# Requests for the first feed-forward matrix, one piece at a time along the attention loop

## The edit

GpSimd asks for the same eight pieces in the same order, with other waits between them: two at the end of the first stage, one behind each of steps 4, 7, 12, 15, 18 and 21 of the loop. The requests for the second matrix stay where they were, behind step 28 and behind the last output projection.

```diff
+        def load_wfc(k):
+            dst = wfcA[:, 4096 * k:4096 * (k + 1)] if k < 4 else wfcB[:, 4096 * (k - 4):4096 * (k - 3)]
+            gp.dma_start(out=dst, in_=wfcT[128 * k:128 * (k + 1), :]).then_inc(s_wfc, 16)
+
         gp.wait_ge(s_V, NT)
-        for k in range(4):
-            gp.dma_start(out=wfcA[:, 4096 * k:4096 * (k + 1)],
-                         in_=wfcT[128 * k:128 * (k + 1), :]).then_inc(s_wfc, 16)
+        load_wfc(0)
+        load_wfc(1)
+        gp.wait_ge(s_PV, 4)
+        load_wfc(2)
+        gp.wait_ge(s_PV, 7)
+        load_wfc(3)
+        gp.wait_ge(s_PV, 12)
+        load_wfc(4)
+        gp.wait_ge(s_PV, 15)
+        load_wfc(5)
+        gp.wait_ge(s_PV, 18)
+        load_wfc(6)
+        gp.wait_ge(s_PV, 21)
+        load_wfc(7)
...
-        gp.wait_ge(s_PV, 12)
-        for k in range(4, 7):
-            gp.dma_start(out=wfcB[:, 4096 * (k - 4):4096 * (k - 3)],
-                         in_=wfcT[128 * k:128 * (k + 1), :]).then_inc(s_wfc, 16)
-        gp.wait_ge(s_PV, 20)
-        gp.dma_start(out=wfcB[:, 4096 * 3:4096 * 4], in_=wfcT[128 * 7:128 * 8, :]
-                     ).then_inc(s_wfc, 16)
         gp.wait_ge(s_PV, 28)
```

## What the kernel has to compute

```python
n = layernorm(x)
g, v = heads(n @ Wg.T + bg), heads(n @ Wv.T + bv)
corr = cosine(g_i, g_j) where i-128 <= j <= i, else 0      # per head
corr = (corr + 1) / 2
denom = mean_j(corr) + 0.5
fitness = 1 / (denom * sum_i(1 / denom))
attn = softmax(corr * fitness[:, None], over the band)
x2 = x + concat_heads(attn @ v) @ Wo.T + bo
h = square(relu(layernorm(x2) @ W_fc.T))                   # 1024 -> 4096
y = h @ W_proj.T                                           # 4096 -> 1024
mem, spikes = 0, 0
for _ in range(5):
    mem = 0.9 * mem + y - (mem > 1)
    spikes += mem > 1
out = x2 + spikes / 5
```

## The kernel as it stood

| what | value |
|---|---|
| median of 3 runs | 809.93 us (809.88 to 811.19) |
| the profiled execution | 810.84 us |
| span of the slowest core in the profile | 809.6 us (cores 806.0 to 809.6) |
| TensorE matmul busy | 729.6 us, 90% |
| VectorE busy | 476.3 us, 59% |
| ScalarE busy | 278.6 us, 34% |
| wfcA pieces x4, from issue to landing (median) | 23.2 us |
| wfcB pieces x4, from issue to landing (median) | 17.2 us |
| x2 stores x16, from issue to landing (median) | 8.8 us |

### One profiled run, no edit

The page is one execution under the profiler, slowest core; times in us unless marked ns, Lnnn a source line. Parts: engine busy times, 40 slices in busy tenths (PEclk is TensorE's granted clock), DMA queues, the critical chain, the costliest instruction groups (busy, mean ns, idle before and its releaser), DMA issues.

```text
span 809.6 us, 12734 instructions; the slowest of 8 cores (806.0 to 809.6 us)
## 1 busy us (share of the span) xinstructions
PE 729.6 (90%) x4292; PEld 344.3 (43%) x4292; DVE 476.3 (59%) x730; ACT 278.6 (34%) x466; POOL 43.7 (5%) x37
## 2 busy tenths in 40 slices
PE   2677989887899589998999999999999999999996
PEld 1233444433455255544444444444444444444442
DVE  1478888872698488855325664335654256633357
ACT  3235555533787487733310023300033100233000
POOL 1112122121000000000000000000000000000000
PEclk9789999998999799999999999999999999999998
DMA  9899456331979865999941230023210012300031
GB/s 169 126 191 223 105 113 121 55 78 33 175 172 164 210 126 194 168 229 209 191 127 53 65 91 2 1 66 90 67 40 0 2 52 74 83 0 1 14 91 52
DMA packets 62657, 81.46 MB, mean 101 GB/s; under 512 B 36609, under 2 KB 40833, under 8 KB 61570
## 3 DMA queue, kind: packets, MB, share of 16 engines
q1 hardware_dynamic: 52082, 57.58, 26.6%
q0 software_dynamic: 10512, 23.07, 19.7%
HBM read 75.39 MB, written 19.92 MB: 118 GB/s over the span
## 4 chain that ended last, share of the span: by engine, by line
PE 65%; DVE 11%; issue 9%; DMA 6%; ACT 5%; SPq 2%; DVEq 1%; ACTq 0%; POOL 0%; POOLq 0%
PE ps L585 27%; PE ps L609 26%; PE ps L634 3%; DMA wg_sb<-wgT 3%; ACT e L945 3%; DMA x2d<-x 3%; PE ps L452 2%; DVE ssq L724 2%; DVE prod L714 2%; PE ps L474 2%; DVE st L674 1%; DVE cnt L846 1%; PE ps L553 1%; PE psT L433 1%; SPq L315 1%
## 5 line engine op out<-in xcount | busy, mean ns | idle before, releaser
L951 ACT ACTIVATE frb<-ps 128x512 f32<-128x512 f32 x128 | 76.6, 598 | 312.8 <-PE ps L585 298.1
L771 DVE TENSOR_TENSOR hA<-frb 128x512 bf16<-128x512 f32 x96 | 64.8, 691 | 78.0 <-ACT frb L951 78.0
L846 DVE SCALAR_TENSOR_TENSOR cnt<-ps,cnt 128x512 bf16<-128x512 f32 x128 | 88.6, 692 | 15.8 <-DVE cnt L841 5.4
L609 PE MATMUL ps<-wpB,hA 128*128 128x512 bf16 x384 | 85.7, 379 | 0.0
L474 PE MATMUL ps<-wg_sb,xnT 128*128 128x512 bf16 x256 | 65.0, 412 | 14.4 <-DMA wg_sb<-wgT 9.3
L841 DVE TENSOR_SCALAR cnt<-ps 128x512 bf16<-128x512 f32 x32 | 22.0, 688 | 93.8 <-PE ps L609 93.8
L585 PE MATMUL ps<-xT2b,wfcB 128*128 128x512 bf16 x256 | 65.7, 379 | 0.0
L585 PE MATMUL ps<-xT2b,wfcA 128*128 128x512 bf16 x256 | 65.7, 379 | 0.0
L585 PE MATMUL ps<-xT2a,wfcB 128*128 128x512 bf16 x256 | 65.7, 379 | 0.0
L585 PE MATMUL ps<-xT2a,wfcA 128*128 128x512 bf16 x256 | 65.7, 379 | 0.0
L945 ACT ACTIVATE e<-ps 128x1024 bf16<-128x1024 f32 (+1 forms) x64 | 60.3, 995 | 9.5 <-PE ps L535 9.4
(11 more groups left out here) (97 smaller groups left out, 944.5 us busy)
## 6 DMA issues: line engine op xcount, KB each, us to landing
xa<-xin SPq DMA_DIRECT2D x16, 512.0 KB, 4.0
xr<-xin SPq DMA_DIRECT2D x16, 512.0 KB, 6.6
x2d<-x SPq DMA_DIRECT2D x16, 512.0 KB, 8.8
x2r<-x2d SPq DMA_DIRECT2D x16, 512.0 KB, 4.2
out<-ob SPq DMA_DIRECT2D x32, 256.0 KB, 2.0
wfcA<-wfcT POOLq DMA_DIRECT2D x4, 1024.0 KB, 23.2
wfcB<-wfcT POOLq DMA_DIRECT2D x4, 1024.0 KB, 17.2
xtd<-xt SPq DMA_DIRECT2D x12, 256.0 KB, 8.8
```

The costliest lines, as they stand in the source:

```text
L609: mm = te.matmul(bank(y0 + nh), hid(f)[:, 128 * tti:128 * tti + 128], wproj(f, nh), start=(f == 0), stop=(f == NF - 1))
L771: ve.tensor_tensor(hid(f), frb[F % 3][:], frb[F % 3][:], ALU.mult).then_inc(s_h, 1)
L846: op = ve.scalar_tensor_tensor(cnt[(n + k) % 2][:], y, TH[k], cnt[(n + k - 1) % 2][:], ALU.is_gt, ALU.add)
L951: sc.activation(frb[F % 3][:], bank(FB[F % 4]), AF.Relu).then_inc(s_r, 1)
```

## Measured

Change in run time: -1.1%.

The changed kernel takes 800.74 us (median of 4 runs, 800.49 to 802.66); the kernel before took 809.93 us beside it (809.88 to 811.19), so the time fell by 9.2 us. The ratio to the kernel before is 0.9887, 95% interval 0.9864 to 0.9909. Four disturbed executions are in no ratio of this document: 915.29 us of the kernel before, and in the experiments 840.23 us with the first four pieces spread alone and 912.42 and 916.30 us with the last four. The profiled execution took 800.96 us; its cores span 793.2 to 799.7 us, the slowest is core 0.

A forecast was written before the change was run, and what follows sets the result against it. The attention loop was taken as a dependent chain with no engine full, halted by one x2 store behind three matrix pieces. Removing 9.4 us (45.6 against 36.2) gave 809.9 - 9.4 = 800.5 us, range 797.5 to 804.

The forecast's parts named there:

- The wait, and not the traffic: Attention loop: VectorE may not write the next x2 tile until a store, 21.46 us in landing, frees its buffer.
- Who is held up by whom: Attention loop: the x2 store, asked for some 6 us after three 1 MB matrix pieces, shares the DMA engines with them.
- The size: Eight loop steps: 45.6 us behind three pieces, 36.2 behind a single piece; the difference, 9.4 us, should go.
- The way to the end: Behind the loop: TensorE runs without a break and pieces land before the feed-forward product, so all 9.4 us reach the end.
- The first four pieces: First half of the matrix: these pieces end no visible wait, so nothing was counted for them.
- The other side: Attention loop: engines near 210 GB/s, four pieces each delay a store 3.5 us, 14 against 9.4; about 814.5 us; slower 0.04.

## Review

### Why the prediction was right

Predicted were 800.5 us; the kernel took 800.74, against 809.93 before. The main cause is one wait: in the kernel before, VectorE could not write an x2 tile (128 rows of x plus the output projection), because the store of the tile two before it was still on its way behind three pieces of the feed-forward matrix that had been asked for together. The sixteen steps around that place, step 12 to step 28 of the attention loop, took 81.79 us on the slowest core of the kernel before and 72.38 us on that of the changed kernel, 9.41 us less; the whole time fell by 9.2 us. A kernel in which the last four pieces alone are spread has the whole gain (ratio 0.9884 to the kernel before, the change 0.9887), and one in which the first four alone are spread has none (1.0012).

**The wait, and not the traffic.** The prediction said that the loop stood still for the store's buffer. With three pieces together as before, but two tiles written to other memory, so that they need not wait for a store, the stores still took 20.8 to 23.1 us to land, and the sixteen steps took 72.21 to 73.01 us on seven of eight cores. The eighth waited 1.66 us for a load of x rows and took 75.48 us, and that kernel took 803.2 us in all. The traffic is paid for where something waits for it.

**Who is held up by whom.** The store was asked for by SyncE, the pieces by GpSimd, and the store took 21.46 us where the two of the same size before it on that core took 5.6 and 6.4. The Trainium skill, in "DMA: Bandwidth & Descriptors", section "Issuing engines are not separate DMA queues", says that transfers asked for by the scalar, sync or gpsimd engine run on the same 16 DMA engines and interleave. This trace agrees: the store, asked for 5.4 us after the third piece, landed at 273.5 us, and the piece at 275.1 (246.6 + 28.5).

**The size.** The prediction took the 45.6 us of eight steps behind three pieces, and the 36.2 us of eight steps behind one piece, from the trace of the kernel before; the difference of 9.4 us came out as 9.41 between the slowest cores. That it fits to a hundredth is luck: on the same core the sixteen steps fell by 9.0 to 10.0 us, and the executions of the changed kernel lie 2.2 us apart. The way to the price was sound: the time of the steps is a better price than the length of the wait itself, 7.6 us, because it holds what follows a wait. Timeline of VectorE on the slowest core of the kernel before, the x2 tiles around the wait:

```profile
260.28 0.69 DVE L786 TENSOR_TENSOR x<-ps,xr 128x512 f32<-128x512 f32 x1
273.59 0.69 DVE L786 TENSOR_TENSOR x<-ps,xr 128x512 f32<-128x512 f32 x1 [7.59 <-DMA x2d<-x]
277.24 0.69 DVE L786 TENSOR_TENSOR x<-ps,xr 128x512 f32<-128x512 f32 x1
284.23 0.68 DVE L786 TENSOR_TENSOR x<-ps,xr 128x512 f32<-128x512 f32 x1
```

From the chain of waits of the same core, the matmuls right behind the wait, with eight of the output projection, and the same later on:

```profile
275.02 0.42 PE ps L553 x2
...
276.63 3.05 PE ps L634 x8
279.68 0.16 PE ps L529 x2
...
285.74 0.30 PE ps L553 x2
...
286.69 1.73 PE ps L634 x8
288.42 0.16 PE ps L529 x2
```

From 260.28 to 273.59 us are 13.3 us, where the changed kernel needs 5.6 (260.03 to 265.66 us on its slowest core): 7.7 us lost. From 277.24 to 284.23 us are 7.0 us where the changed kernel needs 5.1 (269.48 to 274.58): 1.9 us more, with no wait for a DMA in them. They belong to the clock: TensorE had worked 2.28 of 9 us, the granted clock of the next 9 us was 0.66, a mean of stretches at 1.2 and at 2.4 GHz, and the eight matmuls took 3.05 us instead of 1.73. With the others in front of them they took 4.66 us (275.02 to 279.68) instead of 2.68 (285.74 to 288.42), 2.0 us more. The Trainium skill, in "TensorE: Matmul & The Clock Gate", Part 1, says that the engine's default is the throttled clock and that activity releases it. This trace agrees: the granted clock is 0.66 in the 9 us behind the stretch with little work, and 1.00 in the 9 us after them.

**The way to the end.** It was said that the whole gain reaches the end, since TensorE works without a break behind the loop. From step 28 to the end there are 482.2 us before and 482.0 after. The eighth piece lands at 297.2 us (286.0 + 11.2), long before the first feed-forward product at 336.7 us. The change left the two requests for the second matrix behind step 28 as they were, and some 19 us behind them VectorE still waits for a store: 2.60 us on the slowest core of the changed kernel, 2.81 on that of the kernel before. That wait stands in the chain that ended last in neither kernel; whether spreading these requests would give anything is open.

**The first four pieces.** They were counted as nothing, since they ended no wait. The kernel with them alone spread took 1.0012 times the time of the kernel before, so that is right. The spread even brings new short waits for a store before step 12: 0.23 to 0.74 us on three cores of that kernel, 0.16 and 0.27 us on two of the changed one.

**The other side.** The fear was that pieces all along the loop would keep the DMA engines full, so that four pieces would each hold up a store by 3.5 us; no row stood behind the 3.5. The engines are as full as feared, with a share of 0.96 and 1.00 at 221 GB/s from 264 to 282 us, and no store held up a tile between steps 12 and 28 on any core in the profiled execution. But the margin is thin. A store has 13 to 14 us until its buffer is wanted (where VectorE waited, the landing time less the wait was 13.2 to 13.9 us); in the changed kernel the slowest one between 240 and 318 us took 11.2 to 13.3 us, by core. With two pieces in the queues a store landed after 12.7 us on one core, which paid nothing, and after 15.5 us on another, which paid 3.1 us. With two pieces together the kernel takes 805.33 us, and with the last four pieces spread as in the change and the first four together one core in eight still waited 2.2 us, behind a single piece, and two waited 0.4 to 0.5.

### What to carry to other kernels

Look in the chain of waits for a small transfer that takes several times its usual time, and ask which bulk load was asked for just ahead of it: weights that are needed 100 us later can be asked for piece by piece, so that a store with a 14 us deadline isn't behind 3 MB. Price such a stall by the time of the same number of steps with and without it, not by the length of the wait. Where the requests can't be spread, another buffer for the tiles in question takes most of the wait away as well (two of them brought 809.7 us to 803.2), until the next transfer in that traffic is the one that is late.

### What the runs showed of the hardware that was not expected

A short wait can cost about twice its length, when the clock falls behind it. In the kernel that asks for two pieces together, waits of 1.6 to 2.5 us cost 1.7 to 2.1 times their length: core 7 waited 1.64 us and lost 3.1. Core 6 waited 0.66 us and lost no more than that. The stretch that holds the wait (263.5 to 265.1 us on core 7, 262.2 to 262.8 on core 6) and the one before it, first core 7 and then core 6: busy us and instructions of PE, PEld, DVE, ACT and POOL, granted clock, DMA share, GB/s.

```profile
253.00:262.00 9.00, 7.90 (x98) 4.59 (x97) 8.11 (x16) 7.00 (x11) 0.00 (x0) 1.00 1.00 186
262.00:271.00 9.00, 6.21 (x53) 2.83 (x52) 7.13 (x15) 4.70 (x9) 0.00 (x0) 0.81 0.55 182
...
253.00:262.00 9.00, 7.91 (x96) 4.42 (x92) 7.88 (x16) 7.09 (x11) 0.00 (x0) 1.00 0.99 255
262.00:271.00 9.00, 7.23 (x86) 4.18 (x85) 7.23 (x15) 6.34 (x11) 0.53 (x1) 1.00 0.41 125
```

Eight matmuls of the output projection behind the wait, again core 7 and then core 6:

```profile
267.56 3.33 PE L640 MATMUL ps<-wo_sb,pvT 128*128 128x512 bf16 x8
...
265.06 1.89 PE L640 MATMUL ps<-wo_sb,pvT 128*128 128x512 bf16 x8
```

On core 7 the granted clock is 1.00 up to the wait and 0.81 in the stretch that holds it, and the matmuls take 3.33 us; on core 6 it stays at 1.00, and they take 1.89. The same program also meets the deadline on some cores and misses it on others: with two pieces together the cores lose from 0 to 5.1 us in one execution, and the time is that of the slowest. Why the landing differs among cores is open.
